# Two batches woven into each other by order tables, with one ring of PSUM banks for transposes and dense matmuls

**Trace summary.** One profiled execution on the slowest core, in us unless ns is written; L12 is line 12 of the kernel. 1 busy time (PEld: TensorE's weight loads), 2 busy tenths in 40 slices (PEclk: granted clock), 3 DMA queues, 4 the chain that ended last, 5 costly groups with the idle time before them and its releaser, 6 DMA issues.

```text
span 432.2 us, 7561 instructions
## 1 busy us (share of the span) xinstructions
PE 388.8 (90%) x2242; PEld 222.1 (51%) x2242; DVE 275.0 (64%) x1057; ACT 257.4 (60%) x337; POOL 87.8 (20%) x104
## 2 busy tenths in 40 slices
PE   4792899999979999988999875899999999999887
PEld 2551366566565575533345541557557657655332
DVE  2492987787768885134314565688788888881442
ACT  1532497898858898523121141688888889787220
POOL 1240332322313221010001101222322332230000
PEclk9675699999989999989997775599999999999999
DMA  8859988999986987000000079978999976700001
GB/s 237 351 176 253 272 321 303 333 285 319 295 333 262 337 293 276 3 0 2 0 0 1 2 221 257 332 295 270 328 315 295 342 287 242 275 0 2 1 2 49
DMA packets 32874, 88.21 MB, mean 204 GB/s; under 512 B 3706, under 2 KB 23496, under 8 KB 24652
## 3 DMA queue, kind: packets, MB, share of 16 engines
q1 hardware_dynamic: 26644, 82.56, 56.0%
q10 hardware_dynamic: 6200, 5.25, 4.8%
HBM read 80.90 MB, written 6.82 MB: 203 GB/s over the span
## 4 chain that ended last, share of the span: by engine, by line
PE 68%; issue 9%; DMA 8%; DVE 6%; ACT 6%; SPq 1%; POOL 0%; DVEq 0%; ACTq 0%
PE turned L708 22%; PE ctx_acc L723 13%; PE score L692 11%; PE turned L839 6%; DMA bias<-in_bias_dram 3%; PE score L632 3%; ACT probs L526 3%; PE ctx_acc L853 2%; PE score L853 2%; PE turned L838 2%; PE turned L664 2%; ACT shifted L518 1%; DMA scratch_k<-probs 1%; DMA k_stack<-scratch_k 1%; PE ctx_acc L733 1%
## 5 line engine op out<-in xcount | busy, mean ns | idle before, releaser
L1061 DVE CUSTOM_DVE_ANT_0 shifted<-score,bias 128x512 f32<-128x512 f32 x256 | 166.9, 686 | 31.0 <-issue 30.4
L708 PE MATMUL turned<-const,shifted 128*128 128x128 f32 x1024 | 137.6, 281 | 3.4 <-ACT probs L526 2.8
L526 ACT ACTIVATE probs<-turned 128x1024 f32<-128x1024 f32 x128 | 127.8, 1020 | 17.8 <-PE turned L708 16.4
L708 PEld LDWEIGHTS turned<-const,shifted 128*128 128x128 f32 x1024 | 119.9, 145 | 30.9 <-ACT probs L526 18.8
L518 ACT ACTIVATE shifted<-shifted,minus_max 128x512 f32<-128x512 f32 x128 | 85.1, 715 | 42.6 <-DVE minus_max L1064 42.6
L692 PE MATMUL score<-k_stack,q_stack 73*128 73x512 bf16 (+1 forms) x256 | 92.5, 417 | 19.2 <-issue 14.5
L433 POOL TENSOR_TENSOR shifted<-shifted,row_max 128x512 f32<-128x512 f32 x64 | 66.7, 1042 | 206.4 <-DVE row_max L1061 206.4
L723 PE MATMUL ctx_acc<-probs,v_step 128*32 128x512 f32 x512 | 67.4, 604 | 0.1
L692 PEld LDWEIGHTS score<-k_stack,q_stack 73*128 73x128 bf16 (+1 forms) x256 | 28.0, 116 | 72.1 <-issue 44.3
L448 POOL TENSOR_TENSOR rstd<-rstd,minus_half 128x4 f32<-128x4 f32 x10 | 10.0, 1010 | 102.6 <-DVE rstd L945 102.6
L1066 DVE TENSOR_SCALAR shifted<-shifted,row_max 128x512 f32<-128x512 f32 x64 | 30.7, 480 | 0.0
(11 more groups left out here) (125 smaller groups left out, 286.8 us busy)
## 6 DMA issues: line engine op xcount, KB each, us to landing
bias<-in_bias_dram SPq DMA_DIRECT2D x64, 1024.0 KB, 7.4
scratch_q<-probs SPq DMA_DIRECT2D x12, 384.0 KB, 3.0
q_stack<-scratch_q ACTq DMA_DIRECT2D x12, 144.0 KB
k_stack<-scratch_k ACTq DMA_DIRECT2D x12, 144.0 KB
scratch_k<-probs SPq DMA_DIRECT2D x12, 128.0 KB, 3.0
q_stack<-scratch_q SPq DMA_DIRECT2D x6, 240.0 KB
k_stack<-scratch_k SPq DMA_DIRECT2D x6, 240.0 KB
w<-in_L_cond_W_dram SPq DMA_DIRECT2D x4, 256.0 KB, 8.2
```

The source lines that it names most:

```text
L526: nc.scalar.activation(probs[:, j, 2 * half:2 * half + 2, :], turned[:, 2 * half:2 * half + 2, :], ACT.Exp).then_inc(probs_ready, 1)
L708: mm = nc.tensor.transpose(turned[:, c, t * P:(t + 1) * P], shifted[:, j, t, c * P:(c + 1) * P], ident)
L1061: nc.vector.tensor_tensor_reduce(shifted[:, j, t, :], score[:, BANK[j * QT + t], :], bias[:, j, t, :], 1.0, LOWEST, ALU.add, ALU.max, row_ ...
```

**Starting point.**

| | before |
|---|---|
| time, median of 3 runs | 438.24 us (434.63 to 450.97) |
| the profiled execution: time, span | 434.06 us, 432.2 us |
| PE busy (matmul) | 388.8 us (90%), 2,242 matmuls |
| DVE busy | 275.0 us (64%) |
| ACT busy | 257.4 us (60%) |
| POOL busy | 87.8 us (20%) |
| DMA | 88.21 MB, mean 204 GB/s |
| chain that ended last | PE 68%, issue 9%, DMA 8%, DVE 6%, ACT 6% |

**Computes.**

```python
def layer(src, src_mask, timestep, attention_bias, ...):      # used twice, L0 and L3
    emb = jax.nn.silu(_sin_emb(timestep)) @ W_ada + b_ada
    scale, shift = jnp.split(emb[:, None, :], 2, axis=-1)
    x = _ln(src) * (1.0 + scale) + shift
    q, k, v = ...                                             # x @ W + b, 16 heads of 8
    scores = jnp.einsum('bhqd,bhkd->bhqk', q / math.sqrt(HEAD_DIM), k)
    scores = scores + attention_bias
    scores = jnp.where(src_mask, -jnp.inf, scores.astype(jnp.float32))
    probs = jax.nn.softmax(scores, axis=-1).astype(v.dtype)
    ctx = jnp.einsum('bhqk,bhkd->bhqd', probs, v)
    x = x + (ctx @ Wo + bo)
    h = _ln(x) * g2 + beta2
    ff = _gelu2(h @ W1 + b1) @ W2 + b2
    return x + ff
# L1: y = layernorm(gelu(x @ Wi[e] + bi[e]) @ Wo[e] + bo[e] + x) * gamma[e] + beta[e], e chosen per batch
# L2: rotation of four features by theta and phi of the batch
x = L3(L2(L1(L0(x))))
```

**Patch.**

- The work goes by batch and layer ("blocks" 0 to 3). The dense work that follows block 0's attention is issued among block 1's attention, that of block 1 among block 2's, and so on. The attention of the second layer's first batch needs only block 0's dense results.
- The order on each engine comes from a table of 16 rows, one per step, written out without loops: `s` a score tile, `T` four transposes of one key chunk, `C` a quarter of the context product, `F` the context's transposes, `.` the next dense item; `m` a maximum, `r`, `h`, `p` a subtraction, `n` the context's normalisation, `E` an exponential, `c` the context's copy.
- The 4 PSUM banks of the transposes become a ring that transposes, the turned context and dense items take in the order of TensorE's queue; each use waits for what frees the use four places ahead. Transposes and exponentials go one bank (512 columns) at a time instead of two.
- Sums and differences are written in place in the bias tile, which has 6 slots instead of 4, and the separate buffer is gone; a slot is loaded again after the head's last exponential, from ScalarE's queue instead of SyncE's.
- The subtraction becomes maximum minus value (the exponential has scale -1), which removes the negated maximum. GpSimd subtracts 2 of 4 tiles instead of 1, ScalarE 1 instead of 2.
- Values are read by the matmul where they are stored (9 columns per head) instead of from a staged copy of 32. The value bias and the expert's hidden bias are added by VectorE instead of by a matmul.

```diff
-PE_STEP = "s C0 s T00 s s C1 s C2 s s C3 T01 s T10 s s T11 s s T20 F s s T21 T30 s s T31".split()
-
-
-ACT_STEP = "h1 h2 E00 F E01 E10 h3 E11 E20 E21 E30 h4 E31".split()
-
-
...
+PE_ORDER = (
+    "......sssssssTTsTsT..sssTsTsTsTsT",
+    "sTsTsTsTsTsTsTCsssTTTssTsTsTsTTs",
+    "sCssCsTsTsTsTsCssTsFTssTTsTTsTsT",
...
+    "sTTTTss....TT.TTCsC.sssTT.TsTsTTs.TsTCC.ssFsTsT.sTTTTT..CCC.CTTFTTTTTTTTTTTTCC",
+    "sssCsCsssFsTsTT.sTs.sssT.TssT.",
...
+    "sTTTssTTTCTTTTTTTCssCssTTTssTsTsTTsCssTsFTsTTCTCTCTTTTTTTTTTTCFCCCCF.............",
+)
...
+DVE_ORDER = (
+    "............................m.....m.m.m.r.m.m.m.mr..mmmmrmmmmr",
+    "mmmmrmmmrmmmmmrmmmmr",
...
+ACT_ORDER = (
+    ".............hEEEEhEEhEEEEhEEEhEEE",
+    "EhEEEhhEEEEhEEEchEEEEEhh",
...
+POOL_ORDER = (
+    "...pppppppp",
+    "pppppppp",
...
+BEFORE = [("scalars", 0), ("centre", norm("ada", 0)), ("variance", norm("ada", 0)), ("cond", 0),
+          ("spread", norm("ada", 0)), ("q", 0), ("k", 0), ("keys", 0), ("centre", norm("ada", 1)), ("v", 0)]
+DENSE = [("variance", norm("ada", 1)), ("spread", norm("ada", 1)), ("cond", 1), ("q", 1), ("k", 1), ("v", 1),
+         ("rot", 0), ("rot", 1)]
+for _k in range(BLOCKS):
+    _u = norm("ffn", _k)
+    DENSE += [("back", _k), ("proj", _k), ("centre", _u), ("variance", _u), ("spread", _u)]
+    DENSE += [("hid", FC * _k + _c) for _c in range(FC)]
+    DENSE += [("ffn", _k)] + ["+"] * (FC - 1)
+    if _k < B:
+        DENSE += [("pre", FC * _k + _c) for _c in range(FC)]
+        DENSE += [("expert", _k)] + ["+"] * (FC - 1)
+        for _u in (norm("expert", _k), norm("ada", _k + B)):
+            DENSE += [("centre", _u), ("variance", _u), ("spread", _u)]
+        DENSE += [("q", _k + B), ("k", _k + B), ("v", _k + B)]
+
...
+def ring_items():
+
+    items, dense = list(BEFORE), iter(DENSE)
+    turns = backs = 0
+    for row in PE_ORDER:
+        for what in row:
+            if what == "T":
+                items.append(("turn", turns))
+                turns += 1
+            elif what == "F":
+                items.append(("context", backs))
+                backs += 1
+            elif what == ".":
+                item = next(dense)
+                if item != "+":
+                    items.append(item)
+    assert turns == STEPS * TILES and backs == STEPS and next(dense, None) is None
+    assert steps_of("s", PE_ORDER) == STEPS * TILES and steps_of("C", PE_ORDER) == STEPS * QT
+    return items
+
+
+RING_ITEMS = ring_items()
+RING_PLACE = {item: n for n, item in enumerate(RING_ITEMS)}
...
-        bias = sb("bias", [P, G, QT, S])
-        shifted = sb("shifted", [P, G, QT, S])
+        bias = sb("bias", [P, BIAS_HEADS, QT, S])
         probs = sb("probs", [P, G, QT, S])
...
-        turned = ctx.enter_context(nc.psum_tensor("turned", [P, QT, S], F32))
+        ring = ctx.enter_context(nc.psum_tensor("ring", [P, RING, S], F32))
         ctx_acc = ctx.enter_context(nc.psum_tensor("ctx_acc", [P, S], F32))
-        out_bank = (score[:, 2, :], ctx_acc[:, :])
...
+        def bank_of(item):
+            return ring[:, RING_PLACE[item] % RING, :]
+
+        def probs_of(step, j, c):
+
+            return probs[:, j, c, :] if step % 2 == 0 else probs[:, c, j, :]
...
+        POOL_TILES, DVE_TILE, ACT_TILE = (0, 1), 2, 3
+
+
+        FREED = {
+            "scalars": lambda n: (angle_in, 1),
+            "cond": lambda n: (ada_ready, 2 * (n + 1)),
+            "keys": lambda n: (key_step, 2),
+            "centre": lambda n: (ln_scaled, n + 1),
+            "variance": lambda n: (ln_vareps, n + 1),
+            "spread": lambda n: (ln_normed, n + 1),
+            "q": lambda n: (qk_scaled, 2 * n + 1),
+            "k": lambda n: (qk_scaled, 2 * n + 2),
+            "v": lambda n: (v_stored, QT * (n + 1)),
+            "rot": lambda n: (rot_ready, n + 1),
+            "back": lambda n: (ctx_back_copied, n + 1),
+            "proj": lambda n: (proj_added, n + 1),
+            "hid": lambda n: (act_ready, n + 1),
+            "ffn": lambda n: (ffn_added, n + 1),
+            "pre": lambda n: (pre_ready, n + 1),
+            "expert": lambda n: (expert_added, n + 1),
+            "turn": lambda n: (probs_ready, n + 1),
+            "context": lambda n: (ctx_normed, n + 1),
+        }
...
+            def shift(head, t):
+                pool.wait_ge(row_done, head * QT + t + 1)
+                tile = bias[:, head % BIAS_HEADS, t, :]
+                top = row_max[:, head % BIAS_HEADS, t:t + 1]
+                nc.gpsimd.tensor_tensor(tile, top.to_broadcast([P, S]), tile, ALU.subtract).then_inc(shift_pool, 1)
+
+            meanwhile, shifts = dense(), 0
+            for row in POOL_ORDER:
+                for what in row:
+                    if what == "p":
+                        shift(shifts // len(POOL_TILES), POOL_TILES[shifts % len(POOL_TILES)])
+                        shifts += 1
+                    else:
+                        next(meanwhile)
 
         @block.scalar
...
-            def exp_half(l, i, j, half, first):
-                act.wait_ge(turned_ready, (i + NI * l) * NH + TURNS.index((j, half)) + 1)
-                if j == 0 and not first:
-
-                    act.wait_ge(ctx_ready, (i + NI * l) * 2 + (half - 1))
-                nc.scalar.activation(probs[:, j, 2 * half:2 * half + 2, :], turned[:, 2 * half:2 * half + 2, :],
-                                     ACT.Exp).then_inc(probs_ready, 1)
-
...
+            def shift(head):
+                act.wait_ge(row_done, (head + 1) * QT)
+                tile = bias[:, head % BIAS_HEADS, ACT_TILE, :]
+                nc.scalar.activation(tile, tile, ACT.Identity, scale=-1.0,
+                                     bias=row_max[:, head % BIAS_HEADS, ACT_TILE:ACT_TILE + 1]).then_inc(shift_act, 1)
+
+            def exponential(n):
+                step, j, c = n // TILES, n // QT % G, n % QT
+                act.wait_ge(turned_ready, n + 1)
+                if c == 0 and step > 0:
+                    act.wait_ge(ctx_ready, QT * (step - 1) + j + 1)
+                nc.scalar.activation(probs_of(step, j, c), bank_of(("turn", n)), ACT.Exp, scale=-1.0).then_inc(probs_ready, 1)
+                head = n // QT + BIAS_HEADS
+                if c == QT - 1 and head < STEPS * G:
+
+                    act.dma_start(bias[:, head % BIAS_HEADS, :, :], bias_of(head)).then_inc(bias_in[head % BIAS_HEADS], 16)
+
+            def copy_ctx(step):
+                act.wait_ge(ctx_ready, QT * (step + 1))
+                if step > 0:
+                    act.wait_ge(ctx_turned, step)
+                else:
+                    act.wait_ge(hid_step, 5)
+                nc.scalar.activation(ctx_raw[:, :], ctx_acc[:, :], ACT.Copy).then_inc(ctx_copied, 1)
+
...
+            def open_bank(item):
+
+                place = RING_PLACE[item]
+                if place >= RING:
+                    kind, n = RING_ITEMS[place - RING]
+                    pe.wait_ge(*FREED[kind](n))
+                return ring[:, place % RING, :]
...
-            def turn(l, i, j, half):
-                head = (i + NI * l) * G + j
-                if half == 0:
-
-                    pe.wait_ge(shift_pool, head + 1)
-                    pe.wait_ge(shift_dve, head + 1)
-                    pe.wait_ge(shift_act, (head + 1) * len(ACT_TILES))
-
-                same = [n for n in TURNS if n[1] == half]
-                at = same.index((j, half))
-                if not (isinstance(i, int) and i == 0 and at == 0):
-                    pe.wait_ge(probs_ready, (i + NI * l) * NH + EXPS.index(same[at - 1]) + 1 - (0 if at else NH))
-                for c in range(2 * half, 2 * half + 2):
-                    for t in range(QT):
-                        mm = nc.tensor.transpose(turned[:, c, t * P:(t + 1) * P],
-                                                 shifted[:, j, t, c * P:(c + 1) * P], ident)
-                mm.then_inc(turned_ready, 1)
...
-            def context(l, i, c):
-                step = i + NI * l
-                if c == 0:
-                    pe.wait_ge(v_staged, step + 1)
-                    if not (isinstance(i, int) and i == 0):
-
-                        pe.wait_ge(ctx_normed, step)
-
-                if c % 2 == 0:
-                    pe.wait_ge(probs_ready, step * NH + last_of_half(EXPS, c // 2))
-                for j in range(G):
-                    mm = nc.tensor.matmul(ctx_acc[VW * j:VW * (j + 1), :], v_step[:, c, j, :], probs[:, j, c, :],
-                                          start=(c == 0), stop=(c == QT - 1))
-                if c % 2 == 1:
-                    mm.then_inc(ctx_ready, 1)
-
...
+            def scores(m, general):
+                head, t = m // QT, m % QT
+                n = head % (B * H)
+                if m % TILES == 0:
+                    step = m // TILES
+                    pe.wait_ge(stacks_in[step % NI], 16 * 2 * PARTS * (step // NI + 1))
+                if m >= BANKS:
+                    pe.wait_ge(row_done, m - BANKS + 1)
```

(190 more changed lines are left out.)

1168 lines of the change are left out of this document (517 added, 651 removed).

**Outcome.** Change in run time: +1.6%.

| | before | after |
|---|---|---|
| median | 439.18 us (20 runs, 432.57 to 450.97) | 444.16 us (20 runs, 439.11 to 447.30) |
| ratio to before, 95% interval | | 1.016 (1.012 to 1.020) |
| the profiled execution: time, span | 434.06 us, 432.2 us | 443.63 us, 441.8 us |
| PE busy | 388.8 us | 367.9 us |
| ACT busy | 257.4 us | 229.0 us |

The kernel became 1.6% slower. The ratio compares undisturbed executions alone, as some executions of a kernel run at a lower clock and take longer, so it is not quite the quotient of the two medians, which is 1.011. This is the page of the kernel after: the engines, the 40 slices, and the shares of the chain that ended last.

The account below looks back on a forecast made before the run. TensorE was taken as the bound: 359 - 8 - 18 - 12 = 321 us between start and end, so 40 + 321 + 20 = 381 us, plus 9 us for ramps and misfits: 390 us, range 372 to 412.

Parts of the forecast that it names:

- The work term: TensorE's work at full speed over the whole kernel: 359 us before, less an estimated 8 us of dropped matmuls.
- 9 us for ramps and for places where the fixed order does not fit: An allowance of 9 us, added to the 381 us summed for start, work between and end.
- The start: Preparing one batch at the kernel's beginning: estimated at 40 us instead of 46, holding about 18 us of TensorE work.
- The end: One batch's chain at the kernel's end: estimated at 20 of the 30 us, with 12 us of work in it.
- The way to the other side: In attention, dense items hold shared banks and bias slots free late: 458 us; chance of slower 0.05.

**Why the prediction was wrong.**

The forecast was 390 us, 372 to 412, with the kernel faster; the kernel measured 444.16 us, ratio 1.016 to the one before.

**The main cause.** Weaving one batch into the other put the Q and K parts' trip through DRAM (stored in parts, loaded back as the stacks that the scores need) on TensorE's path twice, each time beside 1 MB bias loads that the other batch's attention had just made room for. TensorE ran out of the other batch's attention and stood idle 12.3 us and 10.4 us for the stacks, and lost about 2.5 us more behind each at the lower clock (6.0 us busy at 0.57 behind the first, 5.0 us at 0.53 behind the second). With the second layer's stack loads left out the kernel took 414.5 us (0.939 of before), and TensorE's idle time fell by 23.0 us, which is those two waits. With eight of 64 bias loads near the two trips left out, and all stacks still loaded and waited for, it took 419.6 us (0.955). Against the 1.016 of the kernel after these are some 34 and 27 us, each give or take 6: several times the 7 us by which the kernel became slower, though they then gain only 27 and 20 us on the kernel before, where the forecast had 49. The trip itself, last store to first score, is 11.4 us in the kernel before, 19.7 and 22.3 us in the one after, and 7.9 and 12.4 us without the eight bias loads. Its length is not all of it: with all loads kept, but seven of these bias loads issued only behind the first step's stacks, the trips took 7.9 and 15.1 us and the kernel still 438.8 us (0.998), as TensorE then waited 6.7 us for the stacks of the following step, which stood behind the held loads.

**The work term was right.** The forecast took 359 us of TensorE work at full speed before and 351 after. Busy time times clock gives 349 us after. TensorE's busy time fell from 388.8 to 367.9 us.

**The step that failed: 9 us for ramps and for places where the fixed order does not fit.** It stood for all idle and low-clock time between the start and the end. Between the first score at 49 us and the last at 396 us there are 347 us with 299 us of work in them, so this term measured 48 us. Of them 28.6 us are the two gaps and what is next to them (212 to 231 us and 298 to 321 us). Another 14.1 us lie in the first layer, from 49 to 200 us, 8 of them in the ramp behind the first score (49 to 72 us: busy 17.5 us at 0.85); no run took these apart. The trace of the kernel before held the warning: a DMA share of 0.7 to 0.8 all through attention and 0.98 in the 16 us behind the second layer's first score, at a clock of 0.50, and this wait ahead of that score (for which the chain of waits shows the stacks' load, landed 1.65 us before):

```profile
PE score L692 <- issue: 6.8, 1, 6.8
```

I summed work and did not ask for the latency of a batch's chain: from the copy of its turned context (137.0 us in the chain of waits of the kernel after) to the store of its last part (204.9 us) it is 68 us, and the trip then adds 20 us, while four attention steps of the other batch take 62 us (by the kernel before, 124 us for eight), and the dense work woven in has to cover the rest. With an 8 us trip it did but for 0.6 us; with 20 us it did not.

**The start was taken at 40 us with 18 us of work, so 22 us of loss; it measured 49 us with 20.5, so 28.5.** Preparing one batch first did not bring the first score forward: it came at 48.7 us, against 42.1 before. Six dense items of the second batch stand ahead of it in TensorE's order, and ahead of these TensorE stood idle for 8.5 us. Putting the scores first did not help: with that edit alone the first score came at 40.4 us, when its stacks landed, but the kernel took 451.9 us (1.023, with 1.001 to 1.044 as the interval), and from 40 to 72 us TensorE was idle 10.5 us at a clock of 0.63, against 7.3 us at 0.75 without the edit. No score can come before its stacks.

**The end was taken at 20 us with 12 of work, so 8 us of loss.** From the last score to the last instruction it is 45.8 us after and 44.0 before; behind 396 us the loss is 16.6 us (45.8 - 19.3 - 9.9). Counted from the last context product, at 412.3 us, the end took 29.5 us and not 20; in the kernel before it took 31.4. One batch's chain alone is short of work but not of latency. In the kernel after, PE's timeline has the last batch's first hidden matmuls at half clock:

```profile
418.31 1.12 PE L664 MATMUL ring<-x,const 128*128 128x512 f32 x2 [0.84 <-DVE x L1065]
420.22 1.02 PE L670 MATMUL ring<-const,squares 128*128 128x1 f32 x8 [0.78 <-ACT squares L532]
422.67 1.09 PE L677 MATMUL ring<-const,rstd 128*128 128x128 f32 x4 [1.43 <-POOL rstd L478]
425.18 0.58 PE L712 MATMUL ring<-ones_bf,hid_bias 3*128 3x512 bf16 x1 [1.42 <-issue]
425.69 2.08 PE L713 MATMUL ring<-y,w 128*128 128x512 f32 x2
```

In the kernel before, the other batch filled such gaps, and the same pair took 1.13 us:

```profile
408.80 1.13 PE L839 MATMUL turned<-shifted,w 128*128 128x512 f32 x2
```

**The way to the other side was named wrongly.** The forecast feared that dense items would hold shared banks against the transposes, and that late bias slots would hold VectorE. Neither shows: in the kernel after, the 1,024 transposes have 1.0 us of idle time before them in all, and VectorE waited 0.4 us in all for bias loads.

```profile
L811 PE MATMUL ring<-const,bias 128*128 128x128 f32 x1024 | 141.3, 276 | 1.0 <-ACT bias L592 0.3
```

The loads hurt, but by the traffic that they put beside another transfer.

**Accounting.** Start 28.5 instead of 22, middle 48 instead of 9, end 16.6 instead of 8, work 349 instead of 351: 6.5 + 39 + 8.6 - 2 = 52 us, which is 441.8 - 390.

**What to carry to other kernels.**

When two independent streams are woven so that each hides the other's chain, sum the bound engine's work, but also write down the latency of one stream's chain, memory trips included, and compare it with the work that the other stream has left to give; what is short comes back once per hand-over, and the clock adds to it. Price a small transfer on that chain by the transfers that it will meet after the change, not by those beside it in the trace: here a trip of 11.4 us became 20 and 22. Leaving eight bias loads out around the hand-overs was worth some 27 us, which a kernel that needs them cannot have; issuing seven of them behind the first stacks instead was worth only 6 to 8 us.

**What the runs showed of the hardware.**

- A 128 KB store to DRAM issued from SyncE's queue landed in 2.6 us in the kernel before, with the DMA share at 0.91 but no bias load in flight, and in 2.5 us in the kernel without the eight bias loads (share 0.60). It took 5.8 us in the kernel after with one 1 MB load in flight from ScalarE's queue and three more issued (share 0.93), and 13.8 us with one in flight and four more issued (share 1.02). So the share alone did not tell how long it would take; what stood beside it did. The Trainium skill, DMA: Bandwidth & Descriptors, section "Issuing engines are not separate DMA queues", says that transfers from different engines run on the same 16 DMA engines and interleave, and its section "Queues, rings and completion order" that each takes turns between the queues packet by packet. The trace agrees: with the bias loads in ScalarE's queue and the store in SyncE's, the store still took 5.8 and 13.8 us.
- TensorE's granted clock fell to half in each of the two long idle stretches of the kernel after (212 to 225 us: 0.67 in the mean; 310 to 321 us: 0.50) and stayed low behind it: 0.57 in the 6 us from 225 us, 0.53 in the 5 us from 321. The two levels are 2.4 and 1.2 GHz. With the eight bias loads left out, the scores of step 8 follow with a wait of 0.6 us, and the clock stayed at full speed there.
- It also fell without a long idle stretch. In the end chain from 413 us on, TensorE had gaps of 0.8 to 1.4 us between pieces of 0.6 to 1.1 us; the clock was 1.00 up to 421 us, 0.56 in the next 2 us and about 0.50 from 423 to 435, and a pair of 512-column matmuls took 2.08 us there, against 1.13 for such a pair in the kernel before.
